# Dividing the attention outputs on GpSimd: VectorE copies outputs and sums out of PSUM, GpSimd raises to the power -1 and multiplies

### Which function is being tuned?

```python
def _L0_xattn_ref(q, k, v):          # q: layernorm(x), k = v: the context
    qh = q.reshape(b * h, d // h, m) # 8 heads of 16 rows, attention over 512 columns
    ...
    qk = jnp.einsum('bdm,bdn->bmn', qh, kh) * scale
    sm = jax.nn.softmax(qk, axis=-1)
    ret = jnp.einsum('bmn,bcn->bcm', sm, vh)

x = x + jnp.tanh(g_xattn[0]) * _L0_xattn_ref(_layernorm(x, axis=-1), ctx_2048, ctx_2048)
x = x + jnp.tanh(g_ffn[0]) * _L0_ffn_ref(_layernorm(x, axis=-1), ...)
```

### What was edited?

VectorE copies the turned outputs together with their sums (128 x 272 elements) out of PSUM into one of two new buffers. GpSimd raises the sums to the power -1 and multiplies. In the slots that prepare a batch it does so after `lower_keys`, in the odd slots at the end. The last three groups (29, 30 and 31) are divided by VectorE as before. TensorE's scores, which take the bank again, wait for the copy instead of the product.

```diff
+        with_sums = [sb(f"with_sums{i}", [P, KC, HG, HD + 1]) for i in range(2)]
+        minus_one = sb("minus_one", [P, KC, HG, 1])
...
                 lower_keys(b, j)
+                if s.at_least(1):
+                    normalise(s)
                 deviation(b, j)
...
+            def normalise(s):
+
+                q, g, b = (s.q - 1) % 4, s.g - 1, 2 * s.r + (s.q + 1) // 2 - 1
+                both = with_sums[q % 2]
...
+                pool.wait_ge(taken, g + 1)
+                pool.tensor_tensor(recip[:, :, :, :], both[:, :, :, HD:HD + 1], minus_one[:, :, :, :], ALU.pow).then_inc(inverse_done, 1)
+                if q % 2 == 0 and not (isinstance(g, int) and g == 0):
+                    pool.wait_ge(back_done, b)
...
+                pool.wait_ge(inverse_done, g + 1)
+                pool.sem_inc(pool_waited, 1)
+                pool.tensor_tensor(dst, both[:, :, :, 0:HD], recip[:, :, :, :].to_broadcast([P, KC, HG, HD]),
+                                   ALU.mult).then_inc(norm_done, 1)
...
                 if has_late(s):
                     reciprocal_deviation(batch_late(s))
                     normed(batch_late(s), 1 if s.q == 1 else 0)
+                if s.q % 2 == 1 and s.at_least(1) and s.before(NG - 2):
+                    normalise(s)
...
+            def take(q, g, bank):
+
+                dve.wait_ge(ot_done, g + 1)
+                if not (isinstance(g, int) and g < 2):
+                    dve.wait_ge(norm_done, g - 1)
+                dve.sem_inc(dve_waited, 1)
+                dve.tensor_copy(with_sums[q % 2][:, :, :, :],
+                                bank.rearrange("p (k h e) -> p k h e", k=KC, h=HG)[:, :, :, 0:HD + 1]).then_inc(taken, 1)
...
-                if s.at_least(1):
+                if s.known() and g >= NG - 2:
                     normalise((q - 1) % 4, g - 1, batch_of_previous(s), bank_of_outputs(s))
+                elif s.at_least(1):
+                    take((q - 1) % 4, g - 1, bank_of_outputs(s))
...
-                        pe.wait_ge(norm_done, g - 2)
+                        pe.wait_ge(taken, g - 2)
```

More of the change, by code:

```diff
@@ L268, in gated_block @@
         o_done = sem("o_done")
-        ot_done, rc_done, norm_done = sem("ot_done"), sem("rc_done"), sem("norm_done")
+        ot_done, rc_done, norm_done, taken = sem("ot_done"), sem("rc_done"), sem("norm_done"), sem("taken")
+        minus_one_set, inverse_done = sem("minus_one_set"), sem("inverse_done")
         back_done, scaled_done, y_done = sem("back_done"), sem("scaled_done"), sem("y_done")
@@ L579, in split_maxima @@
                 pool.tensor_tensor(lo, whole_max, hi, ALU.subtract).then_inc(mlo_done, 1)
+            def normalise(s):
+                q, g, b = (s.q - 1) % 4, s.g - 1, 2 * s.r + (s.q + 1) // 2 - 1
+                both = with_sums[q % 2]
+                if isinstance(g, int) and g == 0:
+                    pool.wait_ge(minus_one_set, 1)
+                pool.wait_ge(taken, g + 1)
+                pool.tensor_tensor(recip[:, :, :, :], both[:, :, :, HD:HD + 1], minus_one[:, :, :, :], ALU.pow).then_inc(inverse_done, 1)
+                if q % 2 == 0 and not (isinstance(g, int) and g == 0):
+                    pool.wait_ge(back_done, b)
+                dst = attn_t[:, :, (q % 2) * GR:(q % 2 + 1) * GR].rearrange("p k (h e) -> p k h e", h=HG)
+                pool.wait_ge(inverse_done, g + 1)
+                pool.sem_inc(pool_waited, 1)
+                pool.tensor_tensor(dst, both[:, :, :, 0:HD], recip[:, :, :, :].to_broadcast([P, KC, HG, HD]),
+                                   ALU.mult).then_inc(norm_done, 1)
             def residual(b, j, n):
@@ L600, in slot @@
                 elif has_back(s):
+                    if s.before(NG - 2):
+                        normalise(s)
                     residual_of(s)
@@ L748, in normalise @@
                 dve.wait_ge(ot_done, g + 1)
+                dve.wait_ge(norm_done, g)
                 dve.reciprocal(recip[:, :, :, :], view[:, :, :, HD:HD + 1]).then_inc(rc_done, 1)
@@ L751, in normalise @@
                     dve.wait_ge(back_done, b)
-                dve.wait_ge(rc_done, g + 1)
+                dve.wait_ge(rc_done, g - (NG - 4))
                 dst = attn_t[:, :, (q % 2) * GR:(q % 2 + 1) * GR].rearrange("p k (h e) -> p k h e", h=HG)
@@ L807, in _ @@
             dve.memset(o_ps[:, :], 0.0).then_inc(o_cleared, 1)
+            dve.memset(minus_one[:, :, :, :], -1.0).then_inc(minus_one_set, 1)
             for u in range(8):
@@ L812, in _ @@
             slots(dve, slot)
-            dve.wait_ge(norm_done, NG - 1)
             normalise(3, NG - 1, B - 1, sb_ps[:, 0, :])
```

### What does the profiler show before the change?

One profiled execution on the slowest core, in us unless ns is written; L12 is line 12 of the kernel. 1 busy time (PEld: TensorE's weight loads), 2 busy tenths in 40 slices (PEclk: granted clock), 3 DMA queues, 4 the chain that ended last, 5 costly groups with the idle time before them and its releaser, 6 DMA issues.

```text
span 1123.4 us, 21490 instructions
## 1 busy us (share of the span) xinstructions
PE 1094.6 (97%) x5718; PEld 738.5 (66%) x5719; DVE 811.1 (72%) x1164; ACT 529.0 (47%) x1055; POOL 569.3 (51%) x624
## 2 busy tenths in 40 slices
PE   2999999999999999999999999999999999999998
PEld 1344444444444448887888878888888888878887
DVE  5799999999999329753443566666666666649887
ACT  1588888888888731111111144444444444421110
POOL 3235544554453313057668257665845756148762
PEclk9999999999999999999999999999999999999999
DMA  8667777777776029934564166667675676433665
GB/s 225 170 182 211 219 222 207 202 236 202 212 202 187 30 77 405 375 139 165 200 222 169 66 197 216 195 182 228 183 223 180 188 222 180 139 105 104 181 195 185
DMA packets 138864, 214.34 MB, mean 191 GB/s; under 512 B 16192, under 2 KB 61760, under 8 KB 138816
## 3 DMA queue, kind: packets, MB, share of 16 engines
q1 hardware_dynamic: 108062, 131.11, 39.5%
q0 software_dynamic: 18016, 61.88, 17.6%
q10 hardware_dynamic: 12738, 20.76, 5.5%
HBM read 117.48 MB, written 91.75 MB: 186 GB/s over the span
## 4 chain that ended last, share of the span: by engine, by line
PE 63%; DVE 0%; ACT 0%; issue 0%
PE score_ps L144 21%; PE score_ps L1763 19%; PE d_ps L1789 10%; PE d_ps L1720 8%; PE o_ps L1720 3%; PE d_ps L1777 1%; PE o_ps L1777 1%; PE o_ps L1672 0%; PE o_ps L1675 0%; DVE y_all L1526 0%; PE score_ps L1684 0%; DVE th L1618 0%; PE o_ps L1692 0%; DVE hid L1623 0%; PE o_ps L1691 0%; ACT th L1379 0%
## 5 line engine op out<-in xcount | busy, mean ns | idle before, releaser
L742 DVE TENSOR_REDUCE maxima<-score_ps 128x2 f32<-128x1024 f32 x256 | 302.4, 1216 | 25.9 <-PE score_ps L856 25.7
L689 ACT ACTIVATE probs<-sb_ps 128x512 f32<-128x512 f32 x512 | 270.3, 595 | 54.8 <-PE sb_ps L883 54.5
L144 PE MATMUL score_ps<-yn_t,w_split 128*128 128x512 f32 x1056 | 254.7, 398 | 0.0
L1763 PE MATMUL score_ps<-w_split,x_split 128*128 x948 | 246.9, 398 | 0.0
L144 PEld LDWEIGHTS score_ps<-yn_t,w_split 128*128 128x128 f32 x1056 | 197.1, 188 | 51.8 <-issue 5.6
L1763 PEld LDWEIGHTS score_ps<-w_split,x_split 128*128 128x128 f32 x948 | 172.2, 188 | 32.5
L856 PE MATMUL score_ps<-places,q_stack 48*128 48x512 f32 x512 | 167.4, 482 | 22.4 <-DMA q_stack<-q_dram 17.3
L883 PE MATMUL sb_ps<-q_stack,places 50*128 50x512 f32 x512 | 172.8, 444 | 0.8 <-ACT probs L689 0.7
L1221 POOL CAST w_split<-w_raw 128x1024 fp32r<-128x1024 f32 x63 | 66.9, 1062 | 180.5 <-POOLq L1321 107.3
L1226 POOL TENSOR_TENSOR w_split<-w_raw,w_split 128x1024 fp32r<-128x1024 f32 x63 | 153.3, 2433 | 4.1
L894 PE MATMUL o_ps<-probs,v_t 128*17 128x512 f32 x1024 | 137.4, 609 | 0.0
(11 more groups left out here) (158 smaller groups left out, 1181.8 us busy)
## 6 DMA issues: line engine op xcount, KB each, us to landing
xs_dram<-zero SPq DMA_DIRECT2D x1, 20224.0 KB, 58.7
res_dram<-stage ACTq DMA_DIRECT2D x79, 256.0 KB, 2.5
places<-k_dram SPq DMA_DIRECT2D x64, 192.0 KB, 3.5
q_stack<-q_dram SPq DMA_DIRECT2D x64, 192.0 KB, 4.0
stage<-xs_dram SPq DMA_DIRECT2D x160, 64.0 KB, 2.3
h_split<-xs_dram SPq DMA_DIRECT2D x156, 64.0 KB, 2.3
w_raw<-in_L_ffn_w_gate_dram POOLq DMA_DIRECT2D x16, 512.0 KB, 4.4
w_raw<-in_L_ffn_w_up_dram POOLq DMA_DIRECT2D x16, 512.0 KB, 6.8
```

What stands on the lines that cost most here:

```text
L144: mm = pe.matmul(dst[i], w[:, k, f * P:(f + 1) * P], self.yn_t[:, b, k, t * self.SPAN:(t + 1) * self.SPAN], start=(k == 0 and n == 0), sto ...
L689: act.activation(probs_of(s.q, c)[:, head(j)[2], :], sb_ps[:, bank_of_score(s, e), :], ACT.Exp, scale=SCALE).then_inc(exp_done, 1)
L742: dve.tensor_reduce(maxima[q % 2][:, :].rearrange("p (h u) -> p u h", u=8)[:, u, :], sa_ps[:, pair_of_unit(q, g, u), :, :], AX_X, ALU.max) ...
L1763: mm = pe.matmul(gu_ps[j], x_split[j][:, b, k, :], w_split[:, bass.ds(at + (a * 3 * ex.PIECE + k * 2 * FE), 2 * FE)], start=(n == 0), stop ...
```

### How fast was the old version?

| what | before |
|---|---|
| time, median of 3 runs | 1124.58 us (1124.49 to 1125.31) |
| profiled execution, its own time | 1125.15 us |
| its span | 1123.4 us |
| PE busy | 1094.6 us (97%) |
| DVE busy | 811.1 us (72%) |
| ACT busy | 529.0 us (47%) |
| POOL busy | 569.3 us (51%) |
| granted TensorE clock | 1.00 |
| one slot of the loop, from a reciprocal (188.68 us) to the next (199.77 us) | 11.09 us |

### Faster or slower?

Run time went up by 6.5%.

| what | before | after |
|---|---|---|
| time, median | 1124.73 us (1124.49 to 1125.31, 4 runs) | 1197.47 us (1196.55 to 1198.21, 4 runs) |
| ratio | | 1.0651, 95% interval 1.0637 to 1.0665 |
| profiled execution, its own time; span | 1125.15; 1123.4 us | 1198.21; 1196.5 us |
| mean granted TensorE clock | 1.00 | 0.957 |
| POOL busy | 569.3 us | 671.7 us |

The kernel became 72.7 us slower. The page after, its busy times in 40 slices, shows at once where: in the attention, the first 15 slices.

What follows compares the result with a forecast made beforehand. The prediction took VectorE to set the attention loop's pace, 11.1 us a slot. 15 odd groups x 0.3 = 4.5 us gained, 14 x 0.1 = 1.5 us lost, so 3 us faster: 1121.5 us, range 1114 to 1143 us.

Steps and rivals of the forecast that it cites:

- The copy and the product on GpSimd: Per group in attention: VectorE's copy of 272 columns takes about 0.43 us, GpSimd's product of 256 columns about 0.68 us.
- The power of sixteen columns at 0.7 us: In GpSimd's division, raising sixteen columns to the power -1 takes 0.7 us; one column takes 549 ns.
- Which slots pay: Nothing needs the division soon in odd groups; the 14 even groups that turn a batch back lose 0.1 us each.
- The sum: Over the attention's groups: 15 odd x 0.3 = 4.5 us gained, 14 even x 0.1 = 1.5 us lost, 3 us faster.
- What a wait costs there: At the 14 turnings back TensorE waits some 0.5 us, costing those groups their 0.3 us saving and 0.1 us more.
- its way to the other side: Power of 2 us: turning back waits 1.8 us, even groups grow over 1 us, about 1138 us; slower had chance 0.36.
- 0.3 us saved in each odd slot, because VectorE sets the pace: In the attention loop VectorE bounds each 11.1 us slot, so less VectorE work saves 0.3 us per odd group.

### Why was the prediction wrong?

The main cause of the slowdown is GpSimd's power of sixteen columns: it takes 2.91 us, and 14 times TensorE has to wait for the product behind it before it can turn a batch's finished outputs (`attn_t`) back. A slot is one group's turn in the attention; the even slots from 2 to 28 hold these 14 turnings back. With the power taken out and nothing else moved back (VectorE took the reciprocals, GpSimd still multiplied) the kernel took 1125.09 us, against 1197.47 us with it and 1124.21 us before the change.

The prediction was 1121.5 us, with a range up to 1143 us. Its steps:

- **The copy and the product on GpSimd**: forecast 0.43 and 0.68 us, measured 0.43 and 0.62 us. Right.
- **The power of sixteen columns at 0.7 us**: this step failed. The only row was 549 ns for one column, and fifteen more were priced at 0.15 us without a row. Measured: 1018 ns for four columns and 2913 ns for sixteen, that is, 158 ns for each further column ((2913 - 549) / 15). The Trainium skill, "GPSIMD Engine Reference", section "Elementwise — side-by-side cycle accounting", puts a two-input addition on this engine at about 2.6 cycles an element; at the 1.2 GHz that it gives, an estimate for fifteen more columns is some 33 ns. The trace agrees for the subtraction (221 ns for sixteen columns, where an addition of one takes 190 to 211 ns), while the power costs about seventy times that estimate for each further column.
- **Which slots pay**: right. The growth lies entirely in the 14 even slots that turn a batch back, 16.2 us each instead of 11.1 us; with the change made in the odd slots alone the kernel took 1124.94 us. (The sum had 14 x 0.1 as 1.5 us, where it is 1.4; nothing turns on it.)
- **What a wait costs there**: mis-sized. I expected a wait of 0.5 us to cost 0.4 us (the slot's saving of 0.3 and 0.1 more), and a wait of 1.8 us a little over 1 us. With VectorE taking the reciprocals and GpSimd raising four columns that nobody reads, the turning back began 1.06 us late, and the slot grew by 1.0 us where the clock stayed full: there is next to no slack. The change's turning back starts 2.8 us late, 14 x 2.8 = 40 us of the 72.7.
- **The clock**: absent from the prediction, also from its way to the other side, which put a power of 2 us at 1138 us. The granted clock falls to one half while TensorE stands still and stays there for 6.8 us, so each even slot loses some 2.3 us more, 33 us in all (72.7 - 40). With the wait filled by 14 matmuls on all 128 rows the clock stayed full and the kernel took 1169.67 us, 27.8 us less than the change, although its turning back began some 0.5 us later still; the two together (27.8 + 14 x 0.5) give an estimate of 35 us for the clock. The Trainium skill, "TensorE: Matmul & The Clock Gate", section "What's actually happening", says that "the default state is throttled, and activity releases the throttle"; the windows of the change agree, with 1.00 up to the wait, 0.50 in it and for five microseconds of work after it. But with 13 matmuls on 50 rows in the wait the clock fell in 5 of 14 slots with TensorE busy all the time.
- **0.3 us saved in each odd slot, because VectorE sets the pace**: this failed too. From the copy to the next maxima VectorE could go on 0.26 us sooner, but in the change these maxima wait 0.25 us for scores. Before, in the slot with the reciprocal at 199.77 us, the scores for them ended at 200.41 us (199.91 + 0.50) and VectorE's product at 200.47 us (200.05 + 0.42): the two engines arrived together, so that at most 0.06 us could be saved there. TensorE cannot give the scores sooner, since it begins to turn the outputs only when the maxima ahead of them are done, and then still has the next values, the maxima rows and the scores to do. The odd slots stay at 11.1 us in the change. They do so too where it was made in odd slots alone, and there the maxima wait 0.26 us. That this order of TensorE is what holds it is read from the traces; it was not tried with another order.

For this last point, the slot of the kernel before:

```profile
199.91 0.50 PE L856 MATMUL score_ps<-places,q_stack 48*128 48x512 f32 x2
...
200.05 0.42 DVE L754 TENSOR_TENSOR attn_t<-score_ps,recip 128x256 f32<-128x256 f32 x1
```

And one odd slot of the change:

```profile
220.39 0.43 DVE L776 COPY with_sums<-score_ps 128x272 f32<-128x272 f32 x1
...
220.53 0.50 PE L893 MATMUL score_ps<-places,q_stack 48*128 48x512 f32 x2
...
221.07 3.49 DVE L767 TENSOR_REDUCE maxima<-score_ps 128x2 f32<-128x1024 f32 x3 [0.25 <-PE score_ps L893]
```

The copy starts at 220.39 and ends at 220.82, the scores end at 221.03, and the maxima start at 221.07.

### What carries over to other kernels?

Price an operation that moves to another engine at its real width: a row with one column says nothing of sixteen, and a power on GpSimd costs 158 ns for every further column, so the reciprocal belongs on VectorE, where sixteen columns took 0.25 us. A busy engine is not yet the one that sets the pace: look at when its partner's work arrives at the place where time would be saved. And a microsecond that TensorE waits in the middle of dense work can cost nearly two, because the clock can fall with it: here turnings back that came 2.8 us late made their slots 5.2 us longer.

### What did the runs show of the hardware?

- GpSimd's power: 548 to 585 ns for one column of 128 rows (to -0.5), 1018 ns for four and 2913 ns for sixteen (to -1), on a straight line.
- With TensorE's matmuls standing still for about one microsecond the half clock followed in 8 of 14 slots, with 2.7 us in 14 of 14. The half clock lasted 3.4 us (six times) or 6.8 us (twice) behind the short wait, and 6.8 us each time behind the long one.
- TensorE kept fully occupied was not enough to hold the clock. With 13 back-to-back matmuls on 50 rows in the wait it fell in 5 of 14 slots while they ran, and was at one half for 6.8 us each time; with 14 on 128 rows in none. Whether the rows or the one matmul more decide was not separated.
